# Squares of r summed elementwise on VectorE and GpSimd instead of by products with ones

## What was changed

The squares of r no longer go through TensorE. ScalarE still computes all 128 of them, in two streams: those of `squares_d` are added into the f32 tile `acc1` by VectorE, those of `squares_p` into `acc0` by GpSimd. VectorE adds the two tiles (`join_squares`), and one f32 product per half with `invn` (1/4096 everywhere) sums over the partitions and gives the mean square (`chain_ex`). In the first half of a pair each engine adds 16 squares; in the second, VectorE adds 8 and GpSimd 24, and of these all of VectorE's and half of GpSimd's come after the convolution. `stats` runs two chunks behind the convolution, the chains' steps stand later, `centre` takes two blocks a chunk, and a block may be centred only after it is squared. To make room the output tiles go from six to four, `auxb` from two to one, and the first normalised tiles of the second pair move behind the chain.

```diff
+NO = 4
...
-        outf = [sb(f"outf{i}", [128, 512], F32) for i in range(2)]
-        auxb = [sb(f"auxb{i}", [128, 512], BF16) for i in range(2)]
+        acc = [sb(f"acc{i}", [128, TT], F32) for i in range(2)]
+        auxb = sb("auxb", [128, 512], BF16)
...
-        sq = [sb(f"sq{i}", [128, TT], BF16) for i in range(2)]
+        sqp = [sb(f"sqp{i}", [128, TT], BF16) for i in range(2)]
+        sqd = sb("sqd", [128, TT], BF16)
...
+        def squares_p(h):
+
+            odd = list(range(1, NCH, 2))
+            return odd if h % 2 == 0 else odd[:12] + [2, 6, 10, 14, 18, 22, 26, 25, 27, 30, 29, 31]
+
+        def squares_d(h):
+
+            return list(range(0, NCH, 2 if h % 2 == 0 else 4))
+
+        def n_p(h):
+            return sum(len(squares_p(i)) for i in range(h))
+
+        def n_d(h):
+            return sum(len(squares_d(i)) for i in range(h))
...
-            def conv(h, c):
+            def conv_b(h, c):
                 n = 32 * h + 2 * c
                 V.wait_ge(pe_ab, n + 1)
                 V.tensor_copy(R[:, rt(h, 2 * c + 1)], ps[4 + c % 2][:, :]).then_inc(v_r, 1)
+
+            def conv_a(h, c):
+                n = 32 * h + 2 * c
                 V.wait_ge(pe_ab, n + 2)
                 V.tensor_copy(R[:, rt(h, 2 * c)], ps[2 + c % 2][:, :]).then_inc(v_r, 1)
 
-            def centre(h, i):
+            def add_square(h, i):
+                k = n_d(h) + i
+                V.wait_ge(a_sd, k + 1)
+                if i == 0:
+                    if h:
+                        V.wait_ge(pe_ex, h)
+                    V.tensor_copy(acc[1][:, :], sqd[:, :]).then_inc(v_sd, 1)
+                else:
+                    V.wait_ge(v_sd, k)
+                    V.tensor_add(acc[1][:, :], acc[1][:, :], sqd[:, :]).then_inc(v_sd, 1)
+
+            def join_squares(h):
+                V.wait_ge(g_sp, n_p(h + 1))
+                V.wait_ge(v_sd, n_d(h + 1))
+                V.tensor_add(acc[1][:, :], acc[1][:, :], acc[0][:, :]).then_inc(v_ex, 1)
+
+            def centre(h, it, n):
+
                 V.wait_ge(a_mB, h + 1)
-                V.tensor_sub(R[:, rt(h, 4 * i, 4)], R[:, rt(h, 4 * i, 4)], grid(mB, 0, (0, 4), (1, TT))).then_inc(v_cen, 1)
+                V.wait_ge(a_sp, n_p(h) + 1 + max(k for k, i in enumerate(squares_p(h)) if i < it + n))
+                V.wait_ge(a_sd, n_d(h) + 1 + max(k for k, i in enumerate(squares_d(h)) if i < it + n))
+                V.tensor_sub(R[:, rt(h, it, n)], R[:, rt(h, it, n)], grid(mB, 0, (0, n), (1, TT))).then_inc(v_cen[h % 2], n // 2)
 
             def chain_var(h):
...
-                own(V.tensor_scalar(cv[:, EX4], grid(ps[7], 64, (128, 4)), 1.0 / D4, EPS, OP.mult, OP.add), last=False)
+                own(V.tensor_scalar_add(cv[:, EX4], grid(ps[7], 64, (128, 4)), EPS), last=False)
...
             for p in range(2):
                 h0, h1 = 2 * p, 2 * p + 1
                 for c in range(16):
-                    conv(h0, c)
+                    conv_b(h0, c)
+                    if c:
+                        add_square(h0, c - 1)
+                    conv_a(h0, c)
                     if p == 1 and 4 <= c < 12:
                         ln2_aggr(0, c - 4)
                 for c in range(16):
-                    conv(h1, c)
-                    if c == 4:
+                    conv_b(h1, c)
+                    if c == 0:
+                        add_square(h0, 15)
+                    elif c == 1:
+                        join_squares(h0)
+                    elif c == 2:
+                        add_identity(p, 0)
+                    elif c >= 4:
+                        centre(h0, 2 * (c - 4), 2)
+                    conv_a(h1, c)
+                    if c == 7:
                         chain_var(h0)
-                    elif c == 6:
+                    elif c == 9:
                         chain_logits(h0)
-                    elif c == 8:
+                    elif c == 11:
                         chain_gates(h0)
-                    if 4 <= c < 12:
-                        centre(h0, c - 4)
-                    elif p == 1 and c >= 12:
-                        normalise(0, c - 12, c - 11)
-                add_identity(p, 0)
-                for i in range(4):
-                    centre(h1, i)
+                centre(h0, 24, 4)
+                centre(h0, 28, 4)
+                for i in range(8):
+                    add_square(h1, i)
+                    centre(h1, 4 * i, 4)
+                join_squares(h1)
                 chain_var(h1)
-                for i in range(4, 6):
-                    centre(h1, i)
                 chain_logits(h1)
-                for i in range(6, 8):
-                    centre(h1, i)
                 chain_gates(h1)
                 if p == 1:
-                    normalise(0, 4, 8)
+                    V.memset(sqd[:, :], 0.0).then_inc(v_zero, 1)
+                    normalise(0, 0, 8)
...
 
-            if k % 6 < 2:
-                return outf[k % 6][:, :]
-            first = NCH * TT + NX * 2048 + (k % 6 - 2) * 1024
+            first = NCH * TT + NX * 2048 + k % NO * 1024
...
-                if h + c:
-                    S.wait_ge(pe_st, 16 * h + c)
-                S.wait_ge(v_r, n + 1)
-                S.square(sq[1][:, :], R[:, rt(h, 2 * c + 1)]).then_inc(a_sq, 1)
-                S.wait_ge(v_r, n + 2)
-                S.square(sq[0][:, :], R[:, rt(h, 2 * c)]).then_inc(a_sq, 1)
+
+            def square_p(h, it):
+                k = n_p(h) + squares_p(h).index(it)
+                S.wait_ge(v_r, 32 * h + (it ^ 1) + 1)
+                if k >= 2:
+                    S.wait_ge(g_sp, k - 1)
+                S.square(sqp[k % 2][:, :], R[:, rt(h, it)]).then_inc(a_sp, 1)
+
+            def square_d(h, it):
+                k = n_d(h) + squares_d(h).index(it)
+                S.wait_ge(v_r, 32 * h + (it ^ 1) + 1)
+                if k:
+                    S.wait_ge(v_sd, k)
+                S.square(sqd[:, :], R[:, rt(h, it)]).then_inc(a_sd, 1)
 
             def chain_stat(h):
                 S.wait_ge(pe_st, 16 * (h + 1))
                 if h:
                     S.wait_ge(pe_t1, h)
                 S.copy(stat[0:37, :], ps[6][0:37, :]).then_inc(a_st, 1)
-                S.copy(stat[64:96, :], ps[1][64:96, :]).then_inc(a_st, 1)
+
+            def chain_ex(h):
+                S.wait_ge(pe_ex, h + 1)
+                S.copy(stat[64:96, :], ps[7][64:96, :]).then_inc(a_st, 1)
...
+                    if c:
+                        square_d(h0, 2 * c - 2)
+                        square_p(h0, 2 * c - 1)
...
                 for c in range(16):
                     conv(h1, c)
                     if c == 0:
+                        square_d(h0, 30)
+                        square_p(h0, 31)
+                    elif c == 1:
                         chain_stat(h0)
-                    elif c == 2:
+                    elif c == 3:
                         chain_mean(h0)
                     elif c == 5:
+                        chain_ex(h0)
+                    elif c == 8:
                         chain_sigma(h0)
-                    elif c == 7:
+                    elif c == 10:
                         chain_exp(h0)
-                    elif c == 11:
+                    elif c == 14:
                         chain_aux(h0)
+                    if c >= 4:
+                        square_p(h1, 2 * c - 7)
+                square_d(h1, 0)
+                square_p(h1, 2)
                 chain_stat(h1)
                 chain_mean(h1)
+                for i in range(1, 8):
+                    square_d(h1, 4 * i)
+                    for it in {6: (26, 25, 27), 7: (30, 29, 31)}.get(i, (4 * i + 2,)):
+                        square_p(h1, it)
+                chain_ex(h1)
                 chain_sigma(h1)
                 chain_exp(h1)
                 chain_aux(h1)
...
-                T.wait_ge(a_sq, n + 2)
                 for k in (1, 0):
                     it, f, l = 2 * c + k, c == 0 and k == 1, c == 15 and k == 0
                     b = (it + 13) % NCH * CW
                     w = min(128, NCH * CW - b)
-                    mm(ps[6][0:w, :], catb[:, b:b + w], R[:, rt(h, it)], f, l)
-                    m = mm(ps[1][:, :], onesb[:, :], sq[k][:, :], f, l)
+                    m = mm(ps[6][0:w, :], catb[:, b:b + w], R[:, rt(h, it)], f, l)
                 m.then_inc(pe_st, 1)
...
+            def chain_ex(h):
+                T.wait_ge(a_mB, h + 1)
+                T.wait_ge(v_ex, h + 1)
+                mm(ps[7][:, :], invn[:, :], acc[1][:, :], True, True).then_inc(pe_ex, 1)
+
             def chain_t1(h):
...
                 h0, h1 = 2 * p, 2 * p + 1
                 for c in range(16):
                     conv(h0, c)
-                    if c:
-                        stats(h0, c - 1)
+                    if c >= 2:
+                        stats(h0, c - 2)
                     if p == 0 and c == 5:
                         cat_sums()
                 for c in range(16):
                     conv(h1, c)
```

(143 more changed lines are left out.)

1 line of the change is left out of this document (removed).

## What the kernel has to compute

```python
y = irfft(rfft(u, n=2 * L) * rfft(K, n=2 * L), n=2 * L)[..., :L] + D[0] * u
x = layernorm(u + y)                       # mean and variance over 4096 values of each token
gates = softmax(x @ Wr.T)                  # 4 gates
lora = einsum('bse,bseo->bso', gates * 2.0, einsum('bser,eor->bseo', einsum('bsi,eri->bser', x, A), Bm))
out = layernorm(x @ W.T + b + lora)
```

## Baseline

| kernel before | |
|---|---|
| time, median of 3 runs | 1162.09 us (1159.42 to 1163.23) |
| the profiled execution's own time | 1162.59 us |
| its span on the slowest core | 1161.5 us (cores: 1155.1 to 1161.5) |
| TensorE products busy | 1122.0 us, 97% |
| VectorE busy | 295.4 us, 25% |
| ScalarE busy | 222.9 us, 19% |
| GpSimd busy | 86.6 us, 7%, all of it issuing DMAs |
| chain that ended last, share of TensorE | 94% |

### One profiled run, no edit

One profiled execution on the slowest core, in us unless ns is written; L12 is line 12 of the kernel. 1 busy time (PEld: TensorE's weight loads), 2 busy tenths in 40 slices (PEclk: granted clock), 3 DMA queues, 4 the chain that ended last, 5 costly groups with the idle time before them and its releaser, 6 DMA issues.

```text
span 1161.5 us, 13809 instructions; the slowest of 8 cores (1155.1 to 1161.5 us)
## 1 busy us (share of the span) xinstructions
PE 1122.0 (97%) x5200; PEld 521.4 (45%) x5200; DVE 295.4 (25%) x574; ACT 222.9 (19%) x430; POOL 86.6 (7%) x167
## 2 busy tenths in 40 slices
PE   5799999999999999999999999999999999999995
PEld 5544444444444444444444334444444444444442
DVE  4345841010102010101036566202020203030243
ACT  1166611010101010101026650101010101010243
POOL 3000001000000000000030000100001010000000
PEclk9999999999999999999999999999999999999998
DMA  8995007444444444444229803874646565655088
GB/s 148 173 174 93 1 1 121 80 75 73 74 75 74 80 73 82 73 76 74 37 46 164 156 37 110 140 153 72 148 83 136 98 123 111 111 121 94 1 290 290
DMA packets 37025, 120.09 MB, mean 103 GB/s; under 512 B 4864, under 2 KB 5984, under 8 KB 34912
## 3 DMA queue, kind: packets, MB, share of 16 engines
q0 software_dynamic: 22192, 84.82, 44.5%
q1 hardware_dynamic: 14768, 34.39, 8.6%
HBM read 170.45 MB, written 33.55 MB: 176 GB/s over the span
## 4 chain that ended last, share of the span: by engine, by line
PE 94%; DVE 2%; issue 1%; ACT 1%; DMA 0%; DVEq 0%; ACTq 0%
PE ps L640 91%; PE ps L277 3%; ACT sq L549 1%; DVE R L382 1%; DVE R L384 0%; ACT sq L547 0%; DVE band L248 0%; DMA small_sb<-small 0%; PE ps L731 0%; ACT PT L260 0%; PE ps L724 0%; ACT wr L596 0%; DVE NT L242 0%; DVE R L388 0%; DVE bnbuf L443 0%
## 5 line engine op out<-in xcount | busy, mean ns | idle before, releaser
L640 PE MATMUL ps<-wr,R 128*128 128x512 bf16 x3136 | 693.3, 379 | 0.8 <-DVE wr L439 0.6
L640 PEld LDWEIGHTS ps<-wr,R 128*128 128x128 bf16 x3136 | 306.6, 98 | 371.3 <-issue 3.2
L443 DVE BATCH_NORM_STATS2 bnbuf<-scr 128x6 f32<-128x512 bf16 x128 | 88.9, 694 | 681.4 <-ACT scr L630 681.3
L630 ACT CAST scr<-ps 128x512 bf16<-128x512 f32 x128 | 74.9, 585 | 749.7 <-PE ps L640 749.7
L640 PE MATMUL ps<-R 128*128 128x512 bf16 x960 | 215.4, 379 | 0.0
L640 PEld LDWEIGHTS ps<-R 128*128 128x128 bf16 x960 | 93.9, 98 | 113.3
L840 POOL DMA_DIRECT2D wr<-w x98 | 52.0, 537 | 732.6 <-PE ps L640 730.7
L382 DVE CAST R<-ps 128x512 bf16<-128x512 f32 x64 | 44.1, 689 | 59.8 <-PE ps L640 59.8
L640 PE MATMUL ps<-R,catb 128*128 128x512 bf16 (+3 forms) x128 | 48.5, 379 | 6.4 <-ACT sq L549 4.4
L547 ACT ACTIVATE sq<-R 128x512 bf16<-128x512 bf16 x64 | 40.3, 630 | 64.0 <-DVE R L384 35.0
L640 PE MATMUL ps<-sq,onesb 128*128 128x512 bf16 x128 | 48.5, 379 | 0.0
(11 more groups left out here) (155 smaller groups left out, 357.8 us busy)
## 6 DMA issues: line engine op xcount, KB each, us to landing
wr<-w POOLq DMA_DIRECT2D x98, 512.0 KB, 5.1
R<-u POOLq DMA_DIRECT2D x16, 1024.0 KB, 28.4
R<-w POOLq DMA_DIRECT2D x30, 512.0 KB, 5.2
o<-R SPq DMA_DIRECT2D x42, 256.0 KB, 5.7
o<-R SPq DMA_DIRECT2D x20, 512.0 KB, 4.7
o<-wr SPq DMA_DIRECT2D x12, 512.0 KB, 4.8
o<-outf SPq DMA_DIRECT2D x22, 256.0 KB, 5.6
auxb<-lora_bias POOLq DMA_DIRECT2D x16, 34.0 KB, 7.8
```

The lines of the kernel that those rows point to most:

```text
L443: V.bn_stats(bnbuf[:, tb * 48 + os * 6:tb * 48 + os * 6 + 6], scr_of(tb, os)).then_inc(v_bn, 1)
L630: S.copy(scr_of(tb, os), ps[tb][:, :]).then_inc(a_ev, 1)
L640: return T.matmul(out, lhsT, rhs, start=start, stop=stop)
```

## Measured

The edit cost 1.3% of the run time.

| | before | after |
|---|---|---|
| time of the runs compared | 1159.42 to 1163.23 us | 1175.43 and 1178.87 us |
| ratio after to before | | 1.0134, 95% interval 1.0095 to 1.0172 |
| span of the profiled execution's slowest core | 1161.5 us | 1177.8 us |
| mean granted TensorE clock | 0.990 to 0.994 | 0.976 to 0.980 |
| VectorE busy | 295.4 us | 346.4 us |

The change made the kernel slower by 1.3%, about 16 us, where 14 us less was forecast. Two more executions after the change, in which the cores of one die had a lower clock than the others, are left out.

A forecast was written before the change was run, and what follows sets the result against it. The prediction took TensorE to bound the kernel where the change acts: 1162 - 28 - 2 + 4 = 1136 us without new waits, plus 6 us for chunks and 3 us, twice, for GpSimd, about 1148 us, range 1136 to 1165.

The forecast's parts named there:

- Without new waits, 1136 us: Whole kernel: 128 products removed (28 us), wait for squares gone (2), four f32 products added (4), from 1162 to 1136 us.
- TensorE issues a product each 0.214 to 0.221 us: Where the change acts: TensorE issues one 512-column bf16 product per 0.214 to 0.221 us, so a removed product saves its slot.
- 0.1 us for each of 64 chunks, 6 us: In the convolution: VectorE's casts, adds and subtractions come nearly to TensorE's pace, charged 0.1 us a chunk, 6 us.
- GpSimd will make it wait, I estimate 3 us, twice: Behind each pair: TensorE reaches the joined product after 17 us and waits 3 us, twice, for GpSimd's twelve adds.
- The way to the other side: In the convolution: VectorE's and GpSimd's adds hold each other up, 0.69 us more a chunk, 1175 us; slower had chance 0.15.

## Looking back

### Why the prediction was wrong

The main cause of the slower kernel is one wait. In the second half of each pair TensorE reaches the joined product, the f32 product over the squares that VectorE and GpSimd have added up, before this sum is there, and stands idle for 15.3 us, twice. Without the 19 late squares of these halves (those left to do behind the convolution, but for one), and with TensorE's work and order unchanged, the kernel took 1140.6 us instead of 1175 to 1179, and no such wait was left.

**"Without new waits, 1136 us": nearly right.** 128 products less, four f32 products more and the waits for squares gone were put at 26 us. Without the late squares 1140.6 us were measured, 4.6 us more. One new wait is left in that run: at the end of each convolution TensorE stands 2.7 us until VectorE's last casts are done, and in the changed kernel it then ran for some 3.4 us at half clock (132 to 134 us: 0.50), which costs 1.7 us. Twice the two is 8.8 us, so the terms of the 1136 us were rather too cautious by a few us; the runs don't separate them further.

**"TensorE issues a product each 0.214 to 0.221 us": right.** It issued 70 in 15 us in the convolution before and after.

**"0.1 us for each of 64 chunks, 6 us", because VectorE is nearly at TensorE's pace: right in size, not in place.** The two convolutions became 12.7 and 11.6 us shorter. A pair's convolution loses 62 products of squares and two others, 64 x 0.214 = 13.7 us, and about 2 us of waits, and gains an f32 product of 1.0 us: 14.7 us to be had, so 2 to 3 us a pair were lost, nearly all of them in the 2.7 us wait at the end and not chunk by chunk.

**"GpSimd will make it wait, I estimate 3 us, twice": the step that failed.** It was 15.3 us. The estimate let 15 us of VectorE's adds and subtractions run from the end of the convolution, beside 17 us of TensorE's products. TensorE gave even more time, 21.1 us (131.56 to 152.64 us). Three things were wrong on the other side. The work did not start there: ScalarE had put its late squares behind two steps that wait for TensorE, so VectorE and GpSimd stood until 142 us, 11 us after TensorE had begun the linear layer; with thirteen of the twenty squares behind the convolution made before the mean instead of two, and four adds before the subtractions, the wait was 6 us and the kernel took 1158.7 us. The work was longer: VectorE's tail ran from 142.3 us to the end of the join at 167.8, 25.5 us and not 15, with late adds of 1.23 us instead of 0.69 and subtractions of 1.50 us instead of 1.22, because GpSimd's adds (1.16 us alone, 1.46 us on average in that tail) and VectorE's lock each other out; with GpSimd's late adds 16 columns wide the tail took 16.6 us, the wait was 6.3 us and the kernel took 1157.1 us. The two make up the wait: 10.7 us of late start and 25.5 us of tail against TensorE's 21.1 us leave 15.1 of the 15.3 us. And the engines went through one square tile for VectorE and two for GpSimd, in order, so that each waited for the others in turn; what that cost by itself no run shows. The Trainium skill's "GPSIMD Engine Reference", section "Elementwise — side-by-side cycle accounting", gives 4497 ns for an f32 add of 2048 columns; a quarter, 1.12 us, is an estimate from it that the 1.16 us of this trace bear out (here with one bf16 input).

**The cost of an idle TensorE was left out.** Behind each wait of 15.3 us the granted clock was 0.50 for another 4.5 us (167.9 to 172.4 us in the first pair): the joined product took 2.04 us instead of 1.02, and the products behind it lost about 1.2 us. Together with the 1.7 us behind the convolution this is the sum: 15.3 + 2.0 + 1.2 + 1.7 = 20.2 us a pair, against a measured loss of 20.1 and 20.5 us in the linear layer.

**The way to the other side was the right mechanism in the wrong place.** VectorE and GpSimd holding each other up was priced at 0.69 us in each chunk of the convolution, 1175 us in all. In the convolution of the first pair's first half VectorE's adds took 692 ns on average and were not held up, and in that of its second half one of twelve subtractions was (1.30 instead of 0.68 us); the lock acted mainly in the tail behind it. That the total came close to 1175 is chance.

Moving the joined product 48 products later took the wait from 15.3 to 5.0 us, and the time stayed at 1180.3 us, because a second wait of 15.9 us came up, which the first had covered: VectorE adds the identity to a weight stripe in order behind sixteen output tiles, of which the change had cut the buffers from six to four and moved the first eight to this place. With the identity in front of them the same kernel took 1163.0 us.

### What to carry to other kernels

Work taken off a busy engine is only a gain if its replacement ends before that engine asks for the result: follow the replacement from the moment at which its first input is really made, through every in-order queue that it passes (here ScalarE's), and not from the end of the stage. Price adds on VectorE and GpSimd that read SBUF side by side as if they took turns (here an add of 0.69 us took up to 1.65). Where a wait is moved away and the time does not fall, look for the next wait that it had covered before the theory is dropped.

### What the runs showed of the hardware

On the slowest core TensorE's clock was 0.50 from 131.5 to 134.9 us, behind an idle time of 2.7 us (128.9 to 131.6), and 1.00 again from 135. That does not always follow: in the changed kernel a wait of 2.7 us stands at the end of both pairs' convolutions on all eight cores; at 11 of these 16 places a stretch at 0.50 begins within 1.3 us of the wait's end, and at five the clock stays at 1.00. In the 15.3 us wait it was still 1.00 from 152.6 to 155 us and 0.50 from 156 on. A 128x512 f32 add with a bf16 second operand took GpSimd 1.16 us when undisturbed and up to 1.95 us beside VectorE's adds and subtractions; VectorE's own, 0.69 us alone, took 1.65 us beside GpSimd's.
